# A linear-attention kernel: denominators signalled alone, numerators behind the fourth maxima products, pooled rows copied ahead of an eviction, and the two phases joined

### Which function is being tuned?

```python
def softmax_kernel(data, proj, is_query):
    data_n = data * d ** (-0.25)
    dd = jnp.einsum('bhnd,md->bhnm', data_n, proj)
    diag = 0.5 * jnp.sum(data_n * data_n, axis=-1, keepdims=True)
    stab = jnp.max(dd, axis=-1, keepdims=True) if is_query else jnp.max(dd)
    return ratio * (jnp.exp(dd - diag - stab) + KERNEL_EPS)
...
qf, kf = softmax_kernel(q, proj, True), softmax_kernel(k, proj, False)
d_inv = 1.0 / jnp.einsum('bhnm,bhm->bhn', qf, jnp.sum(kf, axis=-2))
context = jnp.einsum('bhnm,bhnd->bhmd', kf, v)
out = jnp.einsum('bhnm,bhmd,bhn->bhnd', qf, context, d_inv)
return out.transpose(0, 2, 1, 3).reshape(b, n, e) @ Wo.T + bo
...
x = _layernorm(x + attention(x))
groups = x.reshape(b, s // 16, 16, d).mean(axis=2)
# all 64 groups are selected; softmax attention among them, then spread over 16 rows each
x = _layernorm(x + spread(attention_of(groups)))
```

### Which lines change?

In the second phase the function that made denominators and then numerators and signalled once is now two, and the denominators have a semaphore of their own, for which the logarithm waits. In the second half of the heads the fourth maxima products stand between the two. ScalarE copies the pooled rows ahead of the eviction of the second numerators. Where the phases meet, the first queries stand ahead of what the last chunk still lacks; its context sums stand in step 0 of the second phase, behind the maxima products, and the sums over batches behind that step's bias. For this step 0 uses banks 4 and 5 in place of 2 and 3 for its second and fourth units, and two small products are put into other banks.

```diff
         CB = 384
         QB, NB, DN, TB, MB = 0, 4, 5, 6, 7
         Q_PAIR = [0, 2, 0, 2]
+        FIRST_Q_PAIR = [0, 4, 0, 4]
+
+        def q_bank(c, t):
+            return (FIRST_Q_PAIR if isinstance(c, int) and c == 0 else Q_PAIR)[t]
+
         Y_BANK = [TB, NB]
         F6_BANK = [DN, TB, DN, TB]
         LAST, L15 = NC - 1, B - 1
...
                 step1(2 * i + 1, 1, i + 1)
                 step1(2 * i + 2, 0, i + 1)
             step1(NC - 1, 1, 0, ahead=False)
-            step1(NC, 0, 0, front=False)
 
 
             def kcopy(b):
...
 
             def bln(d, g, ctx_b=None, bk=DN):
 
-                act.wait_ge(s["bnr"], 2 * d + g + 1)
+                act.wait_ge(s["bnd"], 2 * d + g + 1)
                 if ctx_b is not None:
                     act.wait_ge(s["k2d"], ctx_b + 1)
                 act.activation(rden[g], bank[:, bk, :], ACT.Ln, bias=ssum[:, 2 + g:3 + g]).then_inc(s["bln"], 1)
...
                 if k.b:
                     bln(d, 1)
                     brec(d, 1)
-                    bevac(d, 1)
                 if k.p:
                     pl1(c - 2)
+                if k.b:
+                    bevac(d, 1)
                 if k.f3 is not None:
                     f3(k.f3)
                 if k.a:
...
 
             query(0, 0, 0)
             query(0, 0, 1)
+            step1(NC, 0, 0, front=False)
+            act.wait_ge(s["dTr"], NC)
             squares(0)
             act.wait_ge(s["nst"], 1)
             act.activation(fscale[:], ncs[:], ACT.Exp, scale=-1.0, bias=nstab[:]).then_inc(s["fsc"], 1)
             act.wait_ge(s["fsc"], 1)
-            act.wait_ge(s["cxe"], NC)
             kcopy(0)
             run_steps(act, step2)
 
...
                 step1(2 * i + 1, 1)
                 step1(2 * i + 2, 0)
             step1(NC - 1, 1)
-            step1(NC, 0, front=False)
+
+            dve.wait_ge(s["crr"], NC)
+            dve.tensor_reduce(crow[:], bank[96:97, SB, P:2 * P], AX, ALU.min).then_inc(s["crd"], 1)
             dve.wait_ge(s["c_load4"], 16 * 6)
             dve.wait_ge(s["c_load3"], 16 * 10)
-            dve.tensor_reduce(nstab[:], ncs[:], AX, ALU.min).then_inc(s["nst"], 1)
             dve.wait_ge(s["xsd"], NC)
             xs2 = xsum[:].rearrange("p (b k) g -> p g b k", k=CPB)
             dve.tensor_tensor(xsb[:], xs2[:, :, :, 0], xs2[:, :, :, 1], ALU.add).then_inc(s["xsbd"], 1)
+            dve.wait_ge(s["cbd"], NC)
+            dve.tensor_copy(ncs[:, NC - 1:NC], bank[:, XB, CB:CB + 1]).then_inc(s["ncl"], 1)
+            dve.scalar_tensor_tensor(
+                warg[:].rearrange("p (t h) -> p t h", h=H),
+                bank[:, XB, 256:384].rearrange("p (t h) -> p t h", h=32)[:, :, 0:H],
+                bank[:, XB, CB:CB + 1],
+                negc[1][:].unsqueeze(2).to_broadcast([P, T, H]),
+                ALU.subtract, ALU.add).then_inc(s["wargd"], 1)
+            dve.wait_ge(s["ncl"], 1)
+            dve.tensor_reduce(nstab[:], ncs[:], AX, ALU.min).then_inc(s["nst"], 1)
 
             def query(n, par, o):
                 dve.wait_ge(s["aqH"], 2 * n + o + 1)
...
 
             query(0, 0, 0)
             query(0, 0, 1)
+            for t in range(T):
+                if t == 0:
+                    dve.wait_ge(s["wd"], NC)
+                dve.wait_ge(s["vr"], 2 * (NC - 1) + t // 2 + 1)
+                dve.tensor_tensor(
+                    vw[:, t, :, 0:D],
+                    bank[:, VB + t // 2, (t % 2) * E:(t % 2 + 1) * E].rearrange("p (h d) -> p h d", d=D),
+                    vw[:, t, :, D:2 * D], ALU.mult).then_inc(s["vd"], 1)
             dve.wait_ge(s["bo_ready"], 1)
-            dve.tensor_tensor(bo2[:], bank[:, FB, 0:E], bo2[:], ALU.add).then_inc(s["bo_done"], 1)
+            dve.tensor_tensor(bo2[:], bank[:, SB, E:2 * E], bo2[:], ALU.add).then_inc(s["bo_done"], 1)
             dve.wait_ge(s["svr"], 1)
             dve.tensor_scalar(svs[:].rearrange("p b g -> p g b"),
-                              bank[:, MB, 0:4 * B].rearrange("p (g b) -> p g b", b=B),
+                              bank[:, XB, CB + 16:CB + 16 + 4 * B].rearrange("p (g b) -> p g b", b=B),
                               colsb[:, 6:7], EPS, ALU.add, ALU.mult).then_inc(s["svd"], 1)
-            dve.wait_ge(s["fsc"], 1)
-            dve.wait_ge(s["cxe"], NC)
-            dve.tensor_tensor(csum[:], csum[:], fscale[:].unsqueeze(2).to_broadcast([P, NC, 4]),
-                              ALU.mult).then_inc(s["css"], 1)
-            dve.wait_ge(s["css"], 1)
-            cs2 = csum[:].rearrange("p (b k) q -> p b k q", k=CPB)
-            dve.tensor_tensor(bsum[:], cs2[:, :, 0, :], cs2[:, :, 1, :], ALU.add).then_inc(s["cst"], 1)
-            dve.wait_ge(s["cst"], 1)
-            dve.wait_ge(s["svd"], 1)
-            dve.scalar_tensor_tensor(bsum[:], svs[:], float(M), bsum[:], ALU.mult, ALU.add).then_inc(s["csd"], 1)
+
+            def last_context():
+                dve.wait_ge(s["cxr"], NC)
+                dve.tensor_copy(ctxs[:, NC - 1, :], bank[:, XB, 0:E])
+                dve.tensor_reduce(csum[:, NC - 1, :], bank[:, XB, 0:E].rearrange("p (q m) -> p q m", m=M), AX,
+                                  ALU.add).then_inc(s["cxe"], 1)
+
+            def batch_sums():
+                dve.wait_ge(s["fsc"], 1)
+                dve.wait_ge(s["cxe"], NC)
+                dve.tensor_tensor(csum[:], csum[:], fscale[:].unsqueeze(2).to_broadcast([P, NC, 4]),
+                                  ALU.mult).then_inc(s["css"], 1)
+                dve.wait_ge(s["css"], 1)
+                cs2 = csum[:].rearrange("p (b k) q -> p b k q", k=CPB)
+                dve.tensor_tensor(bsum[:], cs2[:, :, 0, :], cs2[:, :, 1, :], ALU.add).then_inc(s["cst"], 1)
+                dve.wait_ge(s["cst"], 1)
+                dve.wait_ge(s["svd"], 1)
+                dve.scalar_tensor_tensor(bsum[:], svs[:], float(M), bsum[:], ALU.mult, ALU.add).then_inc(s["csd"], 1)
 
             def k1(b):
 
...
             def rowmax(c, t):
 
                 dve.wait_ge(s["add"], T * c + t + 1)
-                b = Q_PAIR[t]
+                b = q_bank(c, t)
                 dve.tensor_reduce(stab[:, t].rearrange("p (g w e h) -> p w e g h", w=2, e=2, h=4)[:, 0],
                                   bank[:, b:b + 2, :].rearrange("p e (g h m) -> p e g h m", g=EH, m=M), AX,
                                   ALU.max).then_inc(s["amx"], 1)
...
             def bnum(d, g, bk=NB):
 
                 dve.wait_ge(s["brt"], 2 * d + g + 1)
+                dve.wait_ge(s["bnr"], 2 * d + g + 1)
                 dve.scalar_tensor_tensor(rden[g], bank[:, bk, :], ssum[:, g:g + 1], rden[g], ALU.add,
                                          ALU.mult).then_inc(s["bna"], 1)
 
...
                 if k.a:
                     rowmax(c, 2)
                     rowmax(c, 3)
+                if isinstance(c, int) and c == 0:
+                    last_context()
                 if k.b:
                     bcheck(d, 1)
                 if k.a:
                     bias(c)
+                if isinstance(c, int) and c == 0:
+                    batch_sums()
                 if k.f6 is not None:
                     f6stats(k.f6, k.xf, range(0, 4))
                 if k.q:
...
                 step1(2 * i + 1, 1)
                 step1(2 * i + 2, 0)
             step1(NC - 1, 1)
-            step1(NC, 0, front=False)
-
-
-            def query_first():
-                pe.wait_ge(s["stage_free"], 3)
-                pe.wait_ge(s["ed"], T * NC)
-                query(0, 0, 0, 0)
-                query(0, 0, 0, 1)
-
-            pe.wait_ge(s["c_load3"], 16 * 10)
-            pe.wait_ge(s["c_load4"], 16 * 6)
-            pe.wait_ge(s["cxe"], NC)
-            for g in range(EH):
-                last = pe.matmul(bank[:, FB, 0:E], bvrep[:, g, :], wos[:, g, :], start=g == 0, stop=g == EH - 1)
-            last.then_inc(s["bo_ready"], 1)
-
-
-            pe.wait_ge(s["xsbd"], 1)
-            pe.wait_ge(s["cxe"], NC)
-            for q in range(4):
+
+            def value_bias():
+                pe.wait_ge(s["c_load3"], 16 * 10)
+                pe.wait_ge(s["c_load4"], 16 * 6)
+                pe.wait_ge(s["crd"], NC)
                 for g in range(EH):
-                    last = pe.matmul(bank[:, MB, q * B:(q + 1) * B], wvsum[:, g, q * P:(q + 1) * P], xsb[:, g, :],
-                                     start=g == 0, stop=g == EH - 1)
-            last.then_inc(s["svr"], 1)
+                    last = pe.matmul(bank[:, SB, E:2 * E], bvrep[:, g, :], wos[:, g, :], start=g == 0, stop=g == EH - 1)
+                last.then_inc(s["bo_ready"], 1)
+
+            def value_sums():
+                pe.wait_ge(s["xsbd"], 1)
+                pe.wait_ge(s["wargd"], NC)
+                for q in range(4):
+                    for g in range(EH):
+                        last = pe.matmul(bank[:, XB, CB + 16 + q * B:CB + 16 + (q + 1) * B],
+                                         wvsum[:, g, q * P:(q + 1) * P], xsb[:, g, :], start=g == 0, stop=g == EH - 1)
```

(63 more changed lines are left out.)

### What did one profiled run look like?

The page is one execution under the profiler, slowest core; times in us unless marked ns, Lnnn a source line. Parts: engine busy times, 40 slices in busy tenths (PEclk is TensorE's granted clock), DMA queues, the critical chain, the costliest instruction groups (busy, mean ns, idle before and its releaser), DMA issues.

```text
span 1209.5 us, 35318 instructions
## 1 busy us (share of the span) xinstructions
PE 1126.5 (93%) x14064; PEld 817.6 (68%) x14064; DVE 843.9 (70%) x1798; ACT 791.4 (65%) x1302; POOL 486.7 (40%) x499
## 2 busy tenths in 40 slices
PE   7999999999999878899999999999999999999995
PEld 6888888888888755566566566566566566566553
DVE  5767777777677644567677677677677677777775
ACT  6777676776777526666666766766766766766741
POOL 3212112112121013535655655655654654654632
PEclk9999999999999988999999999999999999999998
DMA  8333433433334222131333333323233223322112
GB/s 286 135 131 104 142 118 113 147 104 133 127 104 147 96 92 97 64 114 60 99 104 105 98 104 102 98 101 105 98 99 107 97 98 109 96 99 74 43 41 70
DMA packets 59149, 128.85 MB, mean 107 GB/s; under 512 B 4112, under 2 KB 45584, under 8 KB 50912
## 3 DMA queue, kind: packets, MB, share of 16 engines
q1 hardware_dynamic: 58176, 125.27, 30.7%
q0 software_dynamic: 784, 2.43, 0.6%
q10 hardware_dynamic: 144, 0.52, 0.1%
HBM read 73.68 MB, written 54.53 MB: 106 GB/s over the span
## 4 chain that ended last, share of the span: by engine, by line
PE 70%; ACT 10%; DVE 8%; POOL 4%; issue 3%; DMA 3%; SPq 1%; POOLq 0%; ACTq 0%; DVEq 0%
PE bank L1116 11%; PE bank L1105 8%; PE bank L1107 7%; PE bank L1106 7%; PE bank L1342 6%; PE bank L1328 6%; PE bank L1192 5%; PE bank L1309 4%; POOL ef L425 2%; DVE stab L868 2%; PE bank L1377 2%; ACT ef L647 2%; PE bank L1291 2%; ACT vw L625 2%; ACT vw L629 2%
## 5 line engine op out<-in xcount | busy, mean ns | idle before, releaser
L1116 PE MATMUL bank<-pbH,kq 64*128 64x256 f32 x2048 | 231.6, 299 | 25.0 <-DVE stab L868 19.3
L1116 PEld LDWEIGHTS bank<-pbH,kq 64*128 64x128 f32 x2048 | 171.8, 186 | 96.4 <-issue 35.9
L612 ACT ACTIVATE e<-bank 128x1024 f32<-128x1024 f32 x128 | 124.1, 1021 | 122.1 <-PE bank L1313 122.1
L533 ACT ACTIVATE ef<-bank,negc 128x1024 f32<-128x1024 f32 x128 | 142.7, 1115 | 72.0 <-DVE negc L758 70.8
L868 DVE TENSOR_REDUCE stab<-bank 128x16 f32<-128x1024 f32 x128 | 154.3, 1218 | 48.7 <-PE bank L1116 47.2
L758 DVE TENSOR_REDUCE negc<-bank 128x1 f32<-128x1024 f32 x128 | 150.7, 1219 | 2.4 <-PE bank L1116 1.1
L1116 PE MATMUL bank<-pbN,kq 64*128 64x256 f32 x1024 | 144.8, 279 | 0.0
L365 POOL COPY xsum<-xsp 128x2 f32 (+1 forms) x31 | 5.7, 185 | 307.4 <-ACT xHL L505 307.4
L1342 PE MATMUL bank<-wos,oT 128*128 128x256 f32 x496 | 120.4, 386 | 0.0
L1342 PEld LDWEIGHTS bank<-wos,oT 128*128 128x128 f32 x496 | 90.7, 190 | 22.1 <-issue 11.6
L382 POOL TENSOR_TENSOR rstd<-rstd,mhalf 128x4 f32<-128x4 f32 x32 | 32.4, 1014 | 169.2 <-DVE rstd L929 169.2
(11 more groups left out here) (202 smaller groups left out, 2760.5 us busy)
## 6 DMA issues: line engine op xcount, KB each, us to landing
xsplit<-xHL SPq DMA_DIRECT2D x32, 1024.0 KB, 4.8
xHL<-xsplit SPq DMA_DIRECT2D x32, 1024.0 KB, 4.9
xs<-in_x SPq DMA_DIRECT2D x32, 512.0 KB, 6.0
xs<-in_xt SPq DMA_DIRECT2D x31, 512.0 KB, 5.6
out<-ef SPq DMA_DIRECT2D x15, 1024.0 KB, 8.2
bias_rows<-bhl SPq DMA_DIRECT2D x32, 128.0 KB, 1.7
bst<-bias_rows SPq DMA_DIRECT2D x128, 16.0 KB
out<-ef SPq DMA_DIRECT2D x2, 512.0 KB, 2.9
```

What stands on the lines that cost most here:

```text
L533: act.activation(ef[par][:, t, :].rearrange("p (g e f) -> p e g f", g=EH, e=2), bank[:, b:b + 2, :].rearrange("p e (g f) -> p e g f", g=EH ...
L612: act.activation(e2[g][:, 2 * jj:2 * jj + 2, :], bank[:, 2 * jj:2 * jj + 2, :], ACT.Exp).then_inc(s["be"], 1)
L1116: last = pe.matmul(bank[:, b + e, cols_], k_[h_, g, rows_], p_[h_, :], start=n == 0, stop=n == 2)
```

### What were the times without the change?

| | |
|---|---|
| median of 3 runs | 1210.88 us (1209.61 to 1215.05) |
| the profiled execution, own time and span | 1211.34 us, 1209.5 us |
| TensorE busy | 1126.5 us, 93% |
| VectorE, ScalarE, GpSimd busy | 843.9 (70%), 791.4 (65%), 486.7 us (40%) |
| chain that ended last, by engine | PE 70%, ACT 10%, DVE 8%, POOL 4%, issue 3%, DMA 3% |
| granted clock, 409 to 417 us | 1.00 |
| granted clock, 417 to 426, 426 to 432, 432 to 440 us | 0.81, 0.91, 0.64 |
| granted clock, 440 to 446, 446 to 462, 462 to 484 us | 0.72, 0.79, 1.00 |

### Faster or slower?

New time over old: 0.984, so faster.

| | before | after |
|---|---|---|
| median | 1212.04 us (1209.61 to 1215.05, 4 runs) | 1191.52 us (1191.05 to 1196.17, 4 runs) |
| span of the profiled execution | 1209.5 us | 1190.1 us |
| PE, DVE, ACT busy | 1126.5, 843.9, 791.4 us | 1123.8, 843.0, 790.3 us |

The ratio is 0.984, with a 95% interval of 0.980 to 0.987: 15 to 24 us less. No engine has less to do by more than 3 us, while the span is 19.4 us shorter; most of what went is waiting.

The account below looks back on a forecast made before the run. The prediction took the second phase's chain of waits as mostly TensorE. Steps give 8 us and the change of phases 11, in sum 19: 1210.9 - 19 = 1192 us, range 1183 to 1202.

Parts of the forecast that it names:

- the first queries: Change of phases: 24 matmuls of 0.23 us, 5.6 us, after queries placed in the wait for the maxima.
- The change of phases: From last key maxima products to first bias products: 30.3 us would become 19.2, a gain of 11.
- Its other terms: Change of phases: last unit 0.9 us, row of minima and values 3.6, small sums 2, handover 0.7, step's own start 6.4.
- A step without softmax: Second phase, steps without softmax over blocks: bias products start near 736.95 instead of 737.33, 0.35 us a step.
- A step with softmax: Second phase, VectorE busy up to 760.50: bias products move only from 760.74 to about 760.55, 0.2 us.
- What follows the bias products: Second phase, behind the bias products: said to be TensorE's work and to shift with them.
- Two terms for the steps: Second phase: 0.35 us without softmax and 0.2 us with it; fifteen steps of each kind give 8 us.
- What would have turned the result: Fourth maxima products stall TensorE 0.4 us a step and joined phases stay at low clock: about 1218 us.

### Why was the prediction right in its sum, and where its steps missed?

The time fell from 1212.0 to 1191.5 us where 1210.9 to 1192 was forecast. The main cause is the joining of the phases. With it alone the kernel took 1200.4 us against 1211.1 before it, 11.1 us less by the ratio; the order inside the steps alone gave 5 to 6 us (1205.2 us). That the sum came within 1 us of the measured time is luck in part: several of its terms were off, in opposite directions.

**The change of phases** was put at 11 us less, by placing the first queries in TensorE's wait for the last key maxima and the context sums in the waits of step 0. That mechanism held. From the last key products to the first bias products of the second phase it took 30.28 us before and 17.17 after, 13.1 less. The forecast gave 19.2 us for this stretch. The term that was mis-sized is the first queries: it put down 24 products of 0.23 us, 5.6 us, but the kernel has 12 of them there, which took 2.94 us (418.97 to 421.91). Its other terms were 0.6 us too small together: the last key products took 1.6 us and not 0.9, the row of minima and the values 3.9 and not 3.6, the small sums 2.55 and not 2, step 0's own start 6.1 and not 6.4, and the 0.7 us allowed for a handover were not needed, since step 0's products started directly behind the small sums.

What it is made of was not said in the forecast, which only took the products at full clock (and read the old clock as 0.64 to 0.81, though it was 0.91 from 426 to 432 us). Before, TensorE was idle for 7.9 us of the 30.28 and ran at a granted clock of 0.77 on average, part of the time at its lower level (1.2 GHz) and part at its higher (2.4 GHz); a product of 512 columns took 0.43 us where it takes 0.23 at full clock. With 40 filler products in two of the waits and the work in its old order the stretch took 25.8 us at a granted clock of 1.00. So in these traces 4.5 us of the 13.1 are the clock, and the other 8.6 are work that now stands in the waits. The Trainium skill, "TensorE: Matmul & The Clock Gate", Part 1, says that the array's clock is throttled unless TensorE's activity releases it; the trace agrees, with 1.00 from 409 to 417 us and 0.81 from 417 to 426, behind a stall of 2.55 us and a wait of 1.9. That these 4.5 us come through to the total time by the clock alone is not shown: with 40 fillers the loop stalled and the kernel took 1229.6 us, and with five the stretch won only 2.7 us and the kernel took 1210.4 us. The split also differs from trace to trace. The old order took 28.3 us at a clock of 0.82 in the trace of the kernel with the new order inside the steps alone. The joined order took 18.7 us at 0.91, against 17.2 at 1.00, in the trace with the joining alone: its clock had fallen behind the stall of 2.55 us at the end of the first phase's loop, which the change does not touch.

**A step without softmax** was said to win 0.35 us. From its first maxima products to its bias products it won 0.34 (7.48 to 7.14 us), by the mechanism that was given: the denominators alone release the logarithm, the eviction stands behind the copy, and the chain goes through TensorE and the copy of the pooled rows.

**A step with softmax** was said to win 0.2 us, because VectorE was read as busy without a break until the maxima's end. It won 0.35 (6.53 to 6.18 us): 0.20 because the maxima end earlier in the step, and 0.15 because the copy of the pooled rows no longer comes behind them. The step that failed is the reading of a merged row: "2.53 us, x2" for the third and fourth maxima, of 1.22 us each, hid a wait for the fourth products; with these earlier the two take 2.33. With the maxima earlier but the copy of the pooled rows back behind the eviction, the step won nothing (interval of 23.40 us against 23.41 before) and the kernel took 1200.9 us: the copy had been the last to arrive in these steps too (760.59 us against 760.50 for the maxima), and the full 0.35 needs both to move. The copy alone was not tried in these steps.

**What follows the bias products** was said to shift with them. In steps with softmax it did not: ScalarE's copy of the transposed softmax rows fell behind the moved eviction, and the transposes that need its bank waited 0.20 us for it, a wait that wasn't there before. So the interval that follows won 0.09 us instead of 0.34. With that copy ahead of the eviction the kernel took 1189.5 us; the interval fell by another 0.25, and the last bias products came 3.7 us earlier than in the changed kernel.

Two terms for the steps were thus off in opposite ways. A pair of steps won 0.35 + 0.09 = 0.44 us where 0.35 + 0.2 = 0.55 was forecast. Between the bias products of steps 3 and 31 that gave 6.4 us. Steps 1 to 3 gave 2.2 more, so that the steps gave 8.6 us in this trace where 8 was forecast; but these 2.2 are not all the new order, which alone won 1.1 there (64.16 to 63.04 us), while the joining alone lost 0.6 (64.77), and no run shows where the rest comes from. What would have turned the result did not come about: the fourth maxima products followed the denominators at once (718.17 us, behind 717.17 + 1.00), and the clock of the joined phases stayed at 1.00 in this trace. The first phase, which the change leaves alone, was 1.5 us longer in the trace after, and that took back most of what the change of phases won beyond its forecast.

**The end** lost 0.9 us, which was not forecast. Four products of VectorE (out rows of 128x256) took 2.35 us instead of 1.37. In the kernel before, GpSimd's product for the last rows ran behind them; after, it starts 0.5 us after their first:

```profile
1142.94 2.35 DVE L1063 TENSOR_SCALAR ef<-ef,rstd,nmr 128x256 f32<-128x256 f32 x4
```

```profile
1143.45 1.36 POOL L411 TENSOR_TENSOR oT<-vw 128x512 f32<-128x512 f32 x1 [0.75 <-ACT vw L644]
```

The kernel before, in the same place:

```profile
1163.34 1.37 DVE L1025 TENSOR_SCALAR ef<-ef,rstd,nmr 128x256 f32<-128x256 f32 x4
```

```profile
1164.64 1.30 POOL L406 TENSOR_TENSOR oT<-vw 128x512 f32<-128x512 f32 x1 [1.62 <-ACT vw L640]
```

All eight traces of this case agree. The four with the new order inside the steps have the overlap and 2.35 to 2.36 us; the four without it have neither, and 1.37 to 1.38 us, the one with the joining alone among them. So the cost comes with the new order; that the overlap is what makes the products slow is argued from these rows, and no run changed it by itself. The Trainium skill, "Perfetto Trace Analysis", section "Optimizing Scalar/DVE Operations", says that VectorE and GpSimd share a read port of SBUF, which fits them.

### What carries over to other kernels?

Where an engine's order is fixed, ask at each join which of two arrivals is last, and look at the second as well: here the maxima ended 0.09 us ahead of the copy, and with the maxima alone moved forward the step won nothing. What is moved off a path stands in front of something else; list what comes behind its new place. Count the products of each term in the program: 24 query products in the forecast were 12 in the kernel. Where the two phases met here, TensorE's waits cost twice, once as time and once as the clock of the products behind them (0.43 us a product instead of 0.23), and independent work put into them gave back both in the trace of the changed kernel.

### What did the runs show of the hardware?

- Code ahead of a loop can cost time in the loop. Forty products ahead of a loop of TensorE, with the loop unchanged, brought 28 more packets of the instruction queue (59 against 31), 27 of them while three passes of the loop ran, and three stalls of 4.4 us on average at the start of a pass. With five products there it was 32 packets and no stall in the loop. That the place of the loop's code is the reason is inferred from these two runs.
- Leaving the first phase's loop, TensorE stood for 2.55 us before and 2.82 us after in its context sums, waiting for nothing that the profile shows, and for 2.3 to 2.6 us in the other six traces; the change didn't touch this stall. In the trace with the joining alone the clock was 0.61 in the 4.4 us behind it, with TensorE busy throughout.
- In all eight traces four products of VectorE on 128x256 values took 1.37 or 1.38 us while GpSimd's product of 128x512 came behind them, and 2.35 or 2.36 us where it started 0.5 us after the first of them.
- A merged row of two reductions that reads 2.53 us held a wait of 0.2 us; back to back the same two read 2.33.
